# The attention maximum's ring: four single banks of PSUM become two pairs of banks

## The chip, the cores and the metric

The kernel runs on one core of one Trainium2 chip. The metric is the time of one execution on the device, in microseconds (us); the median of three runs stands for the kernel. Granted clock means TensorE's clock as the profile records it, as a share of 2.4 GHz: 0.50 is the lower level of 1.2 GHz, 1.00 the higher. PE is TensorE, DVE VectorE, ACT ScalarE, POOL GpSimd, SP the engine that issues the transfers.

## The reference, cut to what matters

The activations are 2 batches of 1024 rows of 128 values. Six sublayers follow each other, each behind a layer norm and added to the residual: a mixture of experts with capacity (0), the first attention (1), the same mixture again (2), a dense top-2 mixture (3), the second attention (4), and that mixture again (5). The change touches the two attentions.

```python
# sublayer 1, 16 heads of 8, 512 keys for each batch
q = relu(x @ Wq_w.T + Wq_b); k = relu(keys @ Wk_w.T + Wk_b); v = relu(values @ Wv_w.T + Wv_b)
score = einsum('bhsd,bhtd->bhst', qh, kh) / sqrt(8)
attn = softmax(score, axis=-1); a = einsum('bhst,bhtd->bhsd', attn, vh)
# sublayer 4, 16 heads of 8, causal over the batch's 1024 rows
q, k, v = split(x @ W_qkv); q = layernorm(q) * q_scale; k = layernorm(k) * k_scale
scores = where(future, finfo.min, einsum('bshd,bthd->bhst', q / sqrt(8), k))
attn = softmax(scores, axis=-1); out = einsum('bhst,bthd->bshd', attn, v) @ W_out
```

Only the softmax's maximum over the keys is computed in another shape by the change.

## The kernel before, in words

An attention is cut into 16 units. A unit (`attention_units`) is a batch b, a half c of 512 rows of it and a group g of 4 heads. In a unit every score is computed twice. The first time the rows lie on the partitions and the keys along the columns: PE multiplies 128 rows of one head by up to 512 keys into one PSUM bank (line 723), and DVE takes the maximum along the bank (line 1175, tile MX). Such a bank with its reduction is one item of the ring (`max_items`). The second time the keys lie on the partitions: PE multiplies 128 keys by the unit's rows, with three more rows of the operand that hold the negated maximum (line 753), ACT takes the exponential (line 850), and PE multiplies the result by the values (line 771). In the second attention POOL clears the masked triangle of a diagonal block after the exponential (line 500), and a matmul of a mask is added to every diagonal block of the first kind (line 726).

A unit of the first attention has 16 items of 512 columns. In the second attention a unit of half 0 has 11 and one of half 1 has 27, because the blocks end at the diagonal: per 128 rows the diagonal part is 128, 256, 384 or 512 columns wide, and a bank takes 4, 2, 1 or 1 heads of it.

When a unit's items are reduced, DVE turns MX into the negated maximum as three bf16 parts (lines 1187 to 1192, tile MP). PE transposes them (line 735, item T of the ring), DVE copies them out (line 1200), and SP moves them by a transfer into the operand's three last rows. The second matmuls of the unit wait for that.

The ring is `bank(m % 4)`, the four banks 0 to 3. PE waits before item m until DVE has freed item m - 4, and DVE waits for item m until PE has written it:

```python
def ring_bank():
    if m >= 4:
        pe.wait_ge(sm(f"mxfree{a}"), m - 3)
    return bank(m % 4)
```

The second matmuls use banks 4, 5 and 7 in turn, and the products with the values use bank 6, so neither is in the ring.

The order of everything is a list that `attention_plan` writes and that all engines walk. Its steps are M (an item of the maximum), T, E (a second matmul with its exponential), V (the four products with the values of one block of keys), O (ACT's copy of a unit's sums out of bank 6, line 859), Q (in the second attention, two transposes of normalised queries and keys through the ring), N and R (pieces of DVE's work on these), F (four pieces of a reciprocal of the denominators, line 1230 or 1232, after the last unit of a half) and Y (the output projection). The ring's steps are spread evenly over the E steps, so that the first E of unit u comes AHEAD_L0 or AHEAD_L1 ring steps behind the T of unit u. PE and DVE are in order: whatever stands behind a waiting instruction waits too.

## Time and profile before

| what | value |
|---|---|
| median of three runs | 884.7 us (884.23 to 893.1) |
| the profiled execution's own time | 876.65 us |
| its span, first to last instruction | 874.8 us |
| PE busy | 726.7 us, 83% |
| DVE busy | 669.7 us, 77% |
| ACT busy | 375.3 us, 43% |
| the ring's reductions on DVE (line 1175) | 560, 341.0 us |
| the ring's matmuls on PE (line 723) | 640, 227.9 us |

A busy time is the union of an engine's instructions over the span. A mean duration is longer than the distance between two starts, since the next instruction of DVE or PE begins before the one in front has ended. The first attention lies at about 82 to 327 us and its ring runs from 100.8 to about 297 us; the second attention's ring runs from about 493 to 766 us.

### The profile page before, as it was taken

The page shows a single profiled execution, that of the slowest core. Times are in us where ns is not written, and L with a number is a line of the kernel's source. Part 1 is how long each engine was busy: PE and PEld are TensorE (multiplying, and loading weights), DVE is VectorE, ACT ScalarE, POOL GpSimd, SP SyncE. Part 2 cuts the span into 40 slices and gives each one's busy share as a digit, 9 for nine tenths or more (in the row PEclk, how much of TensorE's full clock was granted, in tenths as well). Part 3 has the DMA queues.
Part 4 walks back from the last instruction along what each step waited for, and adds up shares of the span by engine and source line. Part 5 has one row for each costly group of instructions (what it writes and reads, how often), then busy time and mean ns, then how long its engine had stood idle before and what let it go on. Part 6 is the DMA issues. An engine that isn't in the chain of part 4 may idle for free.

```text
span 874.8 us, 12173 instructions
## 1 busy us (share of the span) xinstructions
PE 726.7 (83%) x3899; PEld 312.5 (36%) x3899; DVE 669.7 (77%) x1808; ACT 375.3 (43%) x777; POOL 117.1 (13%) x342
## 2 busy tenths in 40 slices
PE   3897699999999838889937479899999899984885
PEld 2555122222222205565414234333433333332542
DVE  7636589999999836356996899989866999515598
ACT  2311127777777733102005014536777656772100
POOL 8001301000010100000000003302224412221000
PEclk9755659999999976556978559969999999996698
DMA  4200302210000000000000513332200000000001
GB/s 125 73 1 0 90 1 84 84 58 23 14 13 10 12 13 0 1 12 0 1 0 1 144 56 98 104 97 62 62 8 9 17 11 8 8 8 7 0 1 48
DMA packets 20373, 29.83 MB, mean 34 GB/s; under 512 B 5539, under 2 KB 14003, under 8 KB 20307
## 3 DMA queue, kind: packets, MB, share of 16 engines
q1 hardware_dynamic: 20310, 29.06, 12.2%
q8 instruction: 31, 0.51, 0.2%
q14 instruction: 32, 0.26, 0.1%
HBM read 18.25 MB, written 6.16 MB: 28 GB/s over the span
## 4 chain that ended last, share of the span: by engine, by line
PE 48%; DVE 40%; issue 4%; ACT 3%; DMA 3%; SPq 1%; POOL 0%; DVEq 0%; ACTq 0%; POOLq 0%
DVE MX L1175 16%; PE PS L771 11%; PE PS L753 10%; PE PS L723 8%; DVE X L1070 6%; PE PS L523 3%; PE PS L599 3%; ACT PR L850 2%; DVE XD L1232 2%; PE PS L549 2%; PE PS L602 2%; PE PS L600 2%; PE PS L614 1%; PE PS L517 1%; DVE st L909 1%
## 5 line engine op out<-in xcount | busy, mean ns | idle before, releaser
L850 ACT ACTIVATE PR<-PS 128x512 f32<-128x512 f32 (+3 forms) x640 | 301.5, 539 | 210.0 <-PE PS L753 208.9
L1175 DVE TENSOR_REDUCE MX<-PS 128x1 f32<-128x512 f32 (+3 forms) x560 | 341.0, 665 | 52.3 <-PE PS L726 29.0
L723 PE MATMUL PS<-KSB,QSA 72*128 72x512 bf16 (+3 forms) x640 | 227.9, 382 | 41.4 <-DVE MX L1175 17.0
L753 PE MATMUL PS<-QSA,KSB 75*128 75x512 bf16 (+3 forms) x640 | 216.1, 363 | 7.6 <-ACT PR L850 6.3
L771 PE MATMUL PS<-PR,V 128*16 128x512 f32 (+3 forms) x1280 | 155.7, 554 | 3.5 <-ACT PR L850 1.3
L500 POOL TENSOR_SCALAR_AFFINE_SELECT PR<-PR 128x128 f32<-128x128 f32 x256 | 74.7, 300 | 425.7 <-ACT PR L850 421.7
L753 PEld LDWEIGHTS PS<-QSA,KSB 75*128 75x128 bf16 x640 | 60.2, 100 | 184.4 <-ACT PR L850 130.6
L723 PEld LDWEIGHTS PS<-KSB,QSA 72*128 72x128 bf16 x640 | 65.5, 103 | 115.4 <-DVE MX L1175 58.5
L798 ACT ACTIVATE XD<-PS 128x512 f32<-128x512 f32 x24 | 17.7, 764 | 155.2 <-PE PS L517 155.2
L1070 DVE SCALAR_TENSOR_TENSOR X<-PS,SEL,X 128x128 f32<-128x128 f32 x256 | 71.3, 344 | 3.1 <-PE PS L614 1.4
L614 PE MATMUL PS<-We,XD 128*128 128x512 f32 x128 | 66.5, 652 | 3.8 <-DVE X L1070 3.7
L517 PE MATMUL PS<-ident,XN 128*128 128x128 f32 x96 | 23.0, 410 | 44.9 <-DVE XN L919 44.9
L726 PE MATMUL PS<-maskb,identb 128*128 128x128 bf16 x256 | 54.9, 239 | 0.0
L1042 DVE SCALAR_TENSOR_TENSOR X<-PS,X 128x512 f32<-128x512 f32 x20 | 13.8, 688 | 46.4 <-PE PS L602 27.0
L771 PEld LDWEIGHTS PS<-PR,V 128*16 128x16 f32 x1280 | 23.2, 95 | 47.5 <-issue 21.9
L614 PEld LDWEIGHTS PS<-We,XD 128*128 128x128 f32 x128 | 24.0, 204 | 38.0 <-issue 21.1
L517 PEld LDWEIGHTS PS<-ident,XN 128*128 128x128 f32 x96 | 16.2, 185 | 52.3 <-DVE XN L919 48.0
L1232 DVE RECIPROCAL XD<-XD 128x128 f32<-128x128 f32 x20 | 18.9, 945 | 20.2 <-DMA XD<-OG 20.1
L726 PEld LDWEIGHTS PS<-maskb,identb 128*128 128x128 bf16 x256 | 27.5, 108 | 9.8 <-issue 2.2
L919 DVE TENSOR_SCALAR XN<-X,mvb,rsb 128x128 f32<-128x128 f32 x96 | 28.1, 402 | 0.4
L523 PEld LDWEIGHTS PS<-Wg,XD 128*128 128x128 f32 x128 | 27.8, 333 | 0.0
L523 PE MATMUL PS<-Wg,XD 128*128 128x8 f32 x128 | 27.3, 357 | 0.0
(179 smaller groups left out, 589.0 us busy)
## 6 DMA issues: line engine op xcount, KB each, us to landing
QSA<-scr_q SPq DMA_DIRECT2D x96, 96.0 KB
KSB<-scr_k SPq DMA_DIRECT2D x60, 96.0 KB
XD<-OG SPq DMA_DIRECT2D x128, 32.0 KB
scr_q<-XD SPq DMA_DIRECT2D x8, 384.0 KB, 3.6
scr_k<-XN SPq DMA_DIRECT2D x4, 384.0 KB, 4.2
X<-in_L_attn_queries SPq DMA_DIRECT2D x2, 512.0 KB, 3.8
out_x<-X SPq DMA_DIRECT2D x2, 512.0 KB, 2.6
We<-in_L_ffn_We SPq DMA_DIRECT2D x1, 512.0 KB
```

The costliest lines, as they stand in the source:

```text
L500: pool.affine_select(out=blk, in_=blk, compare_op=ALU.is_ge, fill=0.0, base=0, pattern=[[1, P]], channel_multiplier=-1).then_inc(sm("pmask ...
L517: pe.transpose(bank(q % 2)[:, (n % 4) * P:(n % 4 + 1) * P], XN[:, n, :], ident[:, :])\
L523: mm = pe.matmul(bank(2)[:, n * E:(n + 1) * E], XT[:, n * P:(n + 1) * P], Wg[:, :], start=True, stop=True)
L614: mm = pe.matmul(expert_bank(n, a), XT[:, n * P:(n + 1) * P], We[:, 4 * a:4 * a + 4, :].rearrange("p e o -> p (e o)"), start=True, stop=True)
L723: mm = pe.matmul(dst[:, o:o + w], QS[0:SHIFT_ROW, 2 * b + c, 4 * g + i, st * P:(st + 1) * P], keys_of(b, 4 * g + i, t0, w)[0:SHIFT_ROW], s ...
L726: mm = pe.matmul(dst[:, o + w - P:o + w], identb[:, :], maskb[:, :], start=False, stop=True)
L753: pe.matmul(score_bank(n)[:, 0:CH - off], keys_of(b, 4 * g + i, tt * P, P)[0:ROWS], QS[0:ROWS, 2 * b + c, 4 * g + i, off:CH], start=True, ...
L771: pe.matmul(bank(6)[32 * i:32 * i + 2 * DH, off:CH], Vof(b, tt)[:, 4 * g + i, :], PR[:, pv % NSLOT, off:CH], start=k2 == 0, stop=k2 == len ...
L850: act.activation(PR[:, n % NSLOT, off:CH], score_bank(n)[:, 0:CH - off], ACT.Exp)\
L1070: ins = dve.scalar_tensor_tensor(out=X[:, n, :], in0=expert_bank(n, e // 4)[:, (e % 4) * D:(e % 4 + 1) * D], scalar=SEL[:, n, e:e + 1], in ...
L1175: dve.tensor_reduce(MX[:, u % 2, t0 // CH, st, i0:i0 + nh], bank(m % 4)[:, 0:nh * w].rearrange("p (i t) -> p i t", i=nh), AX, ALU.max)\
L1232: link(dve.reciprocal(DEN[:, cols], DEN[:, cols]))
```

## The change: what it does

The ring's four banks become two places, `PS[0]` and `PS[1]`, each a pair of neighbouring banks. An item now fills a pair: two heads of 512 columns, or two of 384 (one at the start of each bank), or four of 256, or four of 128. One reduction on DVE covers them all and frees the pair with one signal. PE waits before item m until item m - 2 has been freed.

The first attention's reductions go from 256 to 128 (1024 columns each), the second's from 304 to 160; of the latter 16 are of 512 columns (4 of 128), 32 of 2 of 384, and 112 of 1024. The matmuls, the masks, the exponentials and the number of elements that DVE reduces stay as they were. T takes a pair for its 12 rows of 512 values; Q puts both of its transposes into one pair. The places of T, N and R, and AHEAD_L0 and AHEAD_L1, are halved with the items.

```diff
--- before.py
+++ after.py
@@ -32,7 +32,7 @@
 SHIFT_ROW = 9 * DH
 ROWS = SHIFT_ROW + 3
 NSLOT = 8
-AHEAD_L0, AHEAD_L1 = 8, 20
+AHEAD_L0, AHEAD_L1 = 4, 10
 
 
 STACK_BEHIND = {1: (4, 5), 2: (6, 7), 3: (8, 9), 4: (10, 11), 5: (12, 13), 6: (14, 15)}
@@ -65,11 +65,11 @@
     items = []
     for st in range(CH // P):
         if not causal or c == 1:
-            items += [(st, 0, CH, i, 1) for i in range(4)]
+            items += [(st, 0, CH, i, 2) for i in (0, 2)]
         if causal:
 
             w = P * (st + 1)
-            nh = {1: 4, 2: 2, 3: 1, 4: 1}[st + 1]
+            nh = 4 if w <= CH // 2 else 2
             items += [(st, c * CH, w, i, nh) for i in range(0, 4, nh)]
     return items
 
@@ -100,13 +100,14 @@
     for u, unit in enumerate(units):
         items = max_items(unit, causal)
         for n, item in enumerate(items):
-            if n == 6 and u >= 1:
+            if n == 3 and u >= 1:
                 at.append(len(ring))
                 ring.append(("T", u - 1))
-            if causal and u in (0, 2, 4) and len(items) - 9 <= n < len(items) - 1:
-                ring.append(("N", u // 2 + 1, n - (len(items) - 9)))
-            if causal and u in (1, 3, 5) and n < 8:
-                ring.append(("R", u // 2 + 1, n))
+            if causal and u in (0, 2, 4) and len(items) - 5 <= n < len(items) - 1:
+                at_n = n - (len(items) - 5)
+                ring += [("N", u // 2 + 1, 2 * at_n), ("N", u // 2 + 1, 2 * at_n + 1)]
+            if causal and u in (1, 3, 5) and n < 4:
+                ring += [("R", u // 2 + 1, 2 * n), ("R", u // 2 + 1, 2 * n + 1)]
             ring.append(("M", u, item))
         if u in (0, 2, 4):
             ring.append(("Q", u // 2 + 1))
@@ -264,6 +265,15 @@
 
         KS_PIECES = NH * TK // (2 * CH)
 
+        def ring_pair(m):
+
+            return PS[m % 2]
+
+        def place(w, i):
+
+            per_bank = CH // w
+            return i // per_bank * CH + i % per_bank * w
+
         def score_bank(n):
 
             return bank((4, 5, 7)[n % 3])
@@ -283,7 +293,7 @@
         block = ctx.enter_context(nc.Block())
 
         PLAN = [attention_plan(False), attention_plan(True)]
-        RING_ITEMS = [{"M": 1, "T": 1}, {"M": 1, "T": 1, "Q": 2}]
+        RING_ITEMS = [{"M": 1, "T": 1}, {"M": 1, "T": 1, "Q": 1}]
 
         def ring_steps(a):
             return [st for st in PLAN[a] for _ in range(RING_ITEMS[a].get(st[0], 0))]
@@ -293,7 +303,7 @@
             return ring_base(a) + ring_steps(a).index(("T", u))
 
         def ring_base(a):
-            return 2 * a
+            return a
 
         N_CONST = 4 + 1 + 1 + E
 
@@ -675,21 +685,21 @@
                 pv = 0
                 diags = 0
 
-                def ring_bank():
-                    if m >= 4:
-                        pe.wait_ge(sm(f"mxfree{a}"), m - 3)
-                    return bank(m % 4)
+                def free_pair():
+                    if m >= 2:
+                        pe.wait_ge(sm(f"mxfree{a}"), m - 1)
+                    return ring_pair(m)
 
                 def transpose_qk(c):
 
                     nonlocal m
                     pe.wait_ge(sm("qkn"), 8 * (c + 1))
+                    dst = free_pair()
                     for w in range(2):
-                        dst = ring_bank()
                         for t in range(4):
-                            mm = pe.transpose(dst[:, t * P:(t + 1) * P], RAW[:, 4 * c + t, w, :], ident[:, :])
-                        mm.then_inc(sm(f"mxp{a}"), 1)
-                        m += 1
+                            mm = pe.transpose(dst[:, w * CH + t * P:w * CH + (t + 1) * P], RAW[:, 4 * c + t, w, :], ident[:, :])
+                    mm.then_inc(sm(f"mxp{a}"), 1)
+                    m += 1
 
                 if a == 1:
                     transpose_qk(0)
@@ -716,10 +726,10 @@
                         if stacked < step[1]:
                             stacked = step[1]
                             pe.wait_ge(sm(f"stack_{stacked % 8}"), 96 * a + (48, 96)[a] * (stacked // 8 + 1))
-                        dst = ring_bank()
+                        dst = free_pair()
                         diag = a == 1 and t0 == c * CH
                         for i in range(i0, i0 + nh):
-                            o = (i - i0) * w
+                            o = place(w, i - i0)
                             mm = pe.matmul(dst[:, o:o + w], QS[0:SHIFT_ROW, 2 * b + c, 4 * g + i, st * P:(st + 1) * P],
                                            keys_of(b, 4 * g + i, t0, w)[0:SHIFT_ROW], start=True, stop=not diag)
                             if diag:
@@ -730,7 +740,7 @@
 
                         u = step[1]
                         pe.wait_ge(sm(f"mp{a}"), u + 1)
-                        dst = ring_bank()[0:12, 0:CH // 2].bitcast(BF16)
+                        dst = free_pair()[0:12, 0:CH // 2].bitcast(BF16)
                         for st in range(4):
                             mm = pe.transpose(dst[:, st * P:(st + 1) * P], MP[:, u % 2, st, :], identb[:, :])
                         mm.then_inc(sm(f"mxp{a}"), 1)
@@ -1097,12 +1107,11 @@
                     nonlocal m
                     if c >= 1:
                         dve.wait_ge(sm("parts1"), 2 * c)
-                    for w in range(2):
-
-                        dve.wait_ge(sm(f"mxp{a}"), m + 1)
-                        dve.tensor_scalar(QF1[:, w, :], bank(m % 4), (qsc, ksc)[w][:, 0:1],
-                                          (float(DH) ** -0.5, 1.0)[w], ALU.mult, ALU.mult).then_inc(sm(f"mxfree{a}"), 1)
-                        m += 1
+                    dve.wait_ge(sm(f"mxp{a}"), m + 1)
+                    link(dve.tensor_scalar(QF1[:, 0, :], ring_pair(m)[:, 0:CH], qsc[:, 0:1], float(DH) ** -0.5, ALU.mult, ALU.mult))
+                    dve.tensor_scalar(QF1[:, 1, :], ring_pair(m)[:, CH:2 * CH], ksc[:, 0:1], 1.0, ALU.mult, ALU.mult)\
+                        .then_inc(sm(f"mxfree{a}"), 1)
+                    m += 1
                     return m
 
                 def split_piece(c, i, scaled, before):
@@ -1172,8 +1181,9 @@
                     if step[0] == "M":
                         _, u, (st, t0, w, i0, nh) = step
                         dve.wait_ge(sm(f"mxp{a}"), m + 1)
-                        dve.tensor_reduce(MX[:, u % 2, t0 // CH, st, i0:i0 + nh],
-                                          bank(m % 4)[:, 0:nh * w].rearrange("p (i t) -> p i t", i=nh), AX, ALU.max)\
+                        pitch = w if w <= CH // 2 else CH
+                        scores = ring_pair(m)[:, 0:nh * pitch].rearrange("p (i t) -> p i t", i=nh)[:, :, 0:w]
+                        dve.tensor_reduce(MX[:, u % 2, t0 // CH, st, i0:i0 + nh], scores, AX, ALU.max)\
                             .then_inc(sm(f"mxfree{a}"), 1)
                         m += 1
                         if step[2] != max_items(units[u], a)[-1]:
@@ -1197,7 +1207,7 @@
                         dve.wait_ge(sm(f"mxp{a}"), m + 1)
                         if u >= 2:
                             dve.wait_ge(sm(f"mrow{a}_{u % 2}"), 16 * (u // 2))
-                        dve.tensor_copy(MT[:, u % 2, :], bank(m % 4)[0:12, 0:CH // 2].bitcast(BF16))\
+                        dve.tensor_copy(MT[:, u % 2, :], ring_pair(m)[0:12, 0:CH // 2].bitcast(BF16))\
                             .then_inc(sm(f"mxfree{a}"), 1)
                         m += 1
                     elif step[0] == "N":
```

On PE the matmuls come in another order. The rows below are PE's in the middle of the first attention, from behind the last item of one unit on: in the changed kernel up to the next unit's third pair, before up to its fifth bank. L723 (L733 in the changed kernel) is a matmul of the ring, L753 (L763) a second matmul, L771 (L781) a product with the values, and L735 (L745) is T; PS is PSUM, and in brackets stand the semaphores waited for: mxfree0 is the ring's free place, p0 an exponential, stack_2 a transfer. Before:

```order
L753 MATMUL PS<-QSA,KSB 128x512 [waits p0]
L723 MATMUL PS<-KSB,QSA 128x512 [waits mxfree0,stack_2]
L753 MATMUL PS<-QSA,KSB 128x512 [waits p0]
L723 MATMUL PS<-KSB,QSA 128x512 [waits mxfree0]
L753 MATMUL PS<-QSA,KSB 128x512 [waits p0]
L723 MATMUL PS<-KSB,QSA 128x512 [waits mxfree0]
L771 MATMUL PS<-PR,V 16x512 [waits p0,og0]
L771 MATMUL PS<-PR,V 16x512 x3
L753 MATMUL PS<-QSA,KSB 128x512 [waits p0]
L723 MATMUL PS<-KSB,QSA 128x512 [waits mxfree0]
```

And in the changed kernel:

```order
L763 MATMUL PS<-QSA,KSB 128x512 [waits p0] x2
L733 MATMUL PS<-KSB,QSA 128x512 [waits mxfree0,stack_2]
L733 MATMUL PS<-KSB,QSA 128x512
L781 MATMUL PS<-PR,V 16x512 [waits p0,og0]
L781 MATMUL PS<-PR,V 16x512 x3
L763 MATMUL PS<-QSA,KSB 128x512 [waits p0] x2
L733 MATMUL PS<-KSB,QSA 128x512 [waits mxfree0]
L733 MATMUL PS<-KSB,QSA 128x512
L763 MATMUL PS<-QSA,KSB 128x512 [waits p0]
L733 MATMUL PS<-KSB,QSA 128x512 [waits mxfree0]
L733 MATMUL PS<-KSB,QSA 128x512
```

Before, one matmul of the ring stood between two second matmuls, each with its own wait for a bank. Now two second matmuls stand together and then two of the ring, of which the first waits for a pair; at the end of these rows two items have only one second matmul between them, and a product with the values follows.

On DVE the rows below are those of a unit in which pieces of the reciprocal fall (L1230, L1240 in the changed kernel), from behind the chain of one unit to the chain of the next. L1175 (L1186) is the reduction, L1200 (L1210) the copy of T, L1188 (L1198) the first instruction of the chain. Before:

```order
L1175 TENSOR_REDUCE MX<-PS 128x1 [waits mxp0,mp0]
L1175 TENSOR_REDUCE MX<-PS 128x1 [waits mxp0] x5
L1200 COPY KSB<-PS 12x512 [waits mrow0_0,mxp0]
L1230 RECIPROCAL XD<-XD 128x128
L1175 TENSOR_REDUCE MX<-PS 128x1 [waits mxp0] x4
L1230 RECIPROCAL XD<-XD 128x128
L1175 TENSOR_REDUCE MX<-PS 128x1 [waits mxp0] x6
L1188 TENSOR_SCALAR MP<-MX 128x4x4 [waits mxfree0]
```

And in the changed kernel:

```order
L1186 TENSOR_REDUCE MX<-PS 128x2 [waits mxp0,mp0]
L1186 TENSOR_REDUCE MX<-PS 128x2 [waits mxp0] x2
L1240 RECIPROCAL XD<-XD 128x128
L1210 COPY KSB<-PS 12x512 [waits mrow0_0,mxp0]
L1186 TENSOR_REDUCE MX<-PS 128x2 [waits mxp0]
L1240 RECIPROCAL XD<-XD 128x128
L1186 TENSOR_REDUCE MX<-PS 128x2 [waits mxp0] x4
L1198 TENSOR_SCALAR MP<-MX 128x4x4 [waits mxfree0]
```

Three reductions of 1024 columns stand ahead of the copy where six of 512 stood, and one now stands between the copy and the second piece where four stood. The first piece of the reciprocal has moved from behind the copy to ahead of it.

## Rows read from the trace of the kernel before

**Rows 1.** The page, part 4: the chain that ended last, share of span by line.

```profile
DVE MX L1175 16%; PE PS L771 11%; PE PS L753 10%; PE PS L723 8%; DVE X L1070 6%; PE PS L523 3%; PE PS L599 3%; ACT PR L850 2%; DVE XD L1232 2%; PE PS L549 2%; PE PS L602 2%; PE PS L600 2%; PE PS L614 1%; PE PS L517 1%; DVE st L909 1%
```

**Rows 2.** Windows: us, busy (xcount) by engine, granted clock, DMA share, GB/s.

```profile
118.00:131.00 13.00, 13.00 (x41) 3.35 (x40) 9.54 (x19) 5.97 (x10) 0.00 (x0) 0.50 0.01 1
172.60:220.90 48.30, 46.87 (x273) 13.75 (x272) 46.94 (x89) 35.49 (x68) 2.53 (x2) 1.00 0.14 41
...
560.00:600.00 40.00, 36.57 (x196) 12.28 (x194) 35.70 (x66) 17.19 (x36) 5.76 (x18) 0.77 0.27 77
...
675.00:735.00 60.00, 54.59 (x390) 19.29 (x389) 57.45 (x109) 35.26 (x84) 18.11 (x64) 0.97 0.04 11
```

**Rows 3.** Groups by form, DVE: name, shape, count | busy us, mean ns | idle.

```profile
L1175 DVE TENSOR_REDUCE MX<-PS 128x1 f32<-128x512 f32 x448 | 279.6, 680 | 39.3 <-PE PS L723 21.0 <-PE PS L726 16.6
...
L1175 DVE TENSOR_REDUCE MX<-PS 128x1 f32<-128x384 f32 x64 | 33.3, 548 | 6.7 <-PE PS L726 6.5
```

**Rows 4.** Timeline of ACT, copies of a unit's sums: start, us, line.

```profile
172.61 0.60 ACT L859 ACTIVATE OG<-PS 128x512 f32<-128x512 f32 x1 [0.66 <-PE PS L771]
185.03 0.60 ACT L859 ACTIVATE OG<-PS 128x512 f32<-128x512 f32 x1 [1.47 <-PE PS L771]
197.72 0.60 ACT L859 ACTIVATE OG<-PS 128x512 f32<-128x512 f32 x1 [1.68 <-PE PS L771]
209.33 0.60 ACT L859 ACTIVATE OG<-PS 128x512 f32<-128x512 f32 x1 [0.66 <-PE PS L771]
220.93 0.60 ACT L859 ACTIVATE OG<-PS 128x512 f32<-128x512 f32 x1 [0.66 <-PE PS L771]
```

**Rows 5.** Timeline of DVE in the first attention: start us, us, line, form.

```profile
227.08 0.95 DVE L1230 RECIPROCAL XD<-XD 128x128 f32<-128x128 f32 x1
227.95 2.41 DVE L1175 TENSOR_REDUCE MX<-PS 128x1 f32<-128x512 f32 x4
...
247.48 0.17 DVE L1188 TENSOR_SCALAR MP<-MX 128x16 bf16<-128x16 f32 x1
...
248.31 3.68 DVE L1175 TENSOR_REDUCE MX<-PS 128x1 f32<-128x512 f32 x6
252.02 0.42 DVE L1200 COPY KSB<-PS 12x512 bf16<-12x512 bf16 x1
252.47 6.29 DVE L1175 TENSOR_REDUCE MX<-PS 128x1 f32<-128x512 f32 x10
```

**Rows 6.** Timeline of PE and DVE in the first attention.

```profile
231.14 3.61 DVE L1175 TENSOR_REDUCE MX<-PS 128x1 f32<-128x512 f32 x6
...
231.83 0.39 PE L723 MATMUL PS<-KSB,QSA 72*128 72x512 bf16 x1 [0.64 <-DVE MX L1175]
...
261.97 0.33 PE L735 MATMUL PS<-identb,MP 128*12 128x128 bf16 x3
262.09 0.62 PE L771 MATMUL PS<-PR,V 128*16 128x512 f32 x3
...
264.47 0.38 PE L753 MATMUL PS<-QSA,KSB 75*128 75x512 bf16 x1
264.69 0.38 PE L723 MATMUL PS<-KSB,QSA 72*128 72x512 bf16 x1
265.00 1.05 PE L771 MATMUL PS<-PR,V 128*16 128x512 f32 x8
265.98 0.39 PE L753 MATMUL PS<-QSA,KSB 75*128 75x512 bf16 x1
```

**Rows 7.** Timeline where the first attention starts, PE then DVE.

```profile
100.08 11.01 PE L723 MATMUL PS<-KSB,QSA 72*128 72x512 bf16 x20 [8.13 <-DMA QSA<-scr_q]
...
100.77 9.66 DVE L1175 TENSOR_REDUCE MX<-PS 128x1 f32<-128x512 f32 x16 [8.76 <-PE PS L723]
```

**Rows 8.** Timeline of PE near the diagonal, with the mask's matmuls.

```profile
711.82 0.22 PE L726 MATMUL PS<-maskb,identb 128*128 128x128 bf16 x1
711.87 0.38 PE L723 MATMUL PS<-KSB,QSA 72*128 72x512 bf16 x1
```

## The prediction

> **What bounds the kernel now.** I read the chain of waits first. DVE's reductions of the ring, line 1175, are its largest part with 16% of the span, ahead of three groups of matmuls with 11, 10 and 8% [rows 1]: the chain runs over both engines in turn. The windows show why. Four units of the first attention take 48.3 us, and PE is busy for 46.87 of them, DVE for 46.94 [rows 2]. Two full engines are coupled by the ring, so what counts is how much one may lag before the other stops.
>
> ACT's copies of a unit's sums mark the units [rows 4]. Without a piece of the reciprocal a unit takes 11.60 us (209.33 to 220.93). With two pieces it takes 12.42 and 12.69 (172.61 to 185.03 to 197.72), 12.55 in the mean. 11.60 is PE's own rate, and the longer ones are DVE's.
>
> Steps on DVE: six reductions of 512 columns take 3.68, one lasts 0.68, so starts are (3.68 - 0.68) / 5 = 0.60 apart [rows 3, 5]. The chain behind a unit's last item takes 248.31 - 247.48 = 0.83, the copy of T 252.47 - 252.02 = 0.45, a piece of the reciprocal 227.95 - 227.08 = 0.87 [rows 5]. Steps on PE [rows 6]: a matmul of 512 columns 264.69 - 264.47 = 0.22; a V step 265.98 - 265.00 = 0.98, and 0.09 more ahead of it (265.00 - 264.69 is 0.31), so 1.07; T 0.12 (261.97 to 262.09) with the same 0.09, 0.21. Handing over costs nothing to DVE's side of PE's wait: the reduction of 231.14 ends at 231.82, and PE's waiting matmul starts at 231.83. A ring matmul lasts 0.38, and I take 0.03 for DVE to follow, an estimate.
>
> **The cost of a reduction.** 384 columns last 548 ns and 512 last 680 [rows 3], which is 1.03 ns a column. So 1024 columns last 0.68 + 0.53 = 1.21 us, and starts are 0.60 + 0.53 = 1.13 apart. A merged instruction saves 2 x 0.60 - 1.13 = 0.07 us. There are 560 - 288 = 272 fewer, 19 us of DVE's time. This is the gain if all of it were on the path; none of it is if PE stays the bound, so its bounds are 19 and 0.
>
> **What the coarser ring adds.** From PE's issue of a pair until DVE has freed it: 0.22 + 0.38 + 0.03 = 0.63, then 1.21. Before, DVE had three more banks, 1.8 us, behind the one in work; now it has one pair, 1.13. A V step alone takes 1.07 of PE. I call a unit's last pair of the maximum b, the one ahead of it a, the next unit's three pairs c, d, e, and behind T stand f, g, h, in the order that PE's and DVE's rows of the changed kernel show. Four legs close a cycle of one unit:
> - b is issued, DVE reduces it, runs the chain, reduces c, and only then may PE issue e: 0.63 + 1.21 + 0.83 + 1.21 = 3.88. PE alone would be there after 0.44 + 0.44 + 0.44 + 1.07 + 0.44 + 0.44 + 0.22 = 3.49.
> - PE goes from e to g: e 0.44, E 0.22, V 1.07, E 0.22, T 0.21, two E 0.44, f 0.44, E 0.22, V 1.07, E 0.22 = 4.55.
> - a may be issued when g is free: 0.63 + 1.21 = 1.84.
> - PE goes from a to b: 0.44 + 1.07 + 0.44 = 1.95.
>
> The sum is 12.22 against 11.60, 0.62 a unit. With two pieces of the reciprocal DVE is late from b on: 0.63 + 1.21 + 0.83, c, d and e 3.39, a piece 0.87, T 0.45, f 1.13, a piece 0.87, g 1.21, and 1.95 back to b = 12.54, as before (12.55). Seven full units have no piece (the second to fourth, and two in each of the next two fours) and five have two: 7 x 0.62 = 4.3 us. At the start DVE is the bound: PE's first matmul is at 100.08 and DVE's at 100.77 [rows 7]; a pair comes 0.43 later at the low clock, and eight merged instructions ahead of the first chain and three behind it save 11 x 0.07: 0.3 less. The first attention: **+4.0 us**.
>
> **The second attention.** Here the merges near the diagonal give the same 0.07 each. A mask's matmul costs 0.05 on PE (711.87 - 711.82) [rows 8].
> - In units of half 1 PE is the bound. Leg one there: the last pair with its masks 0.74, then 1.21, a chain with one more instruction 0.83 + 0.21, and 1.21 = 4.20. PE alone: 0.54 + 0.44 + 0.44 + 1.07 + 0.44 + 0.44 + 0.44 = 3.81. That is 0.39 in five units (the fifth to seventh, thirteenth and fourteenth): +1.9.
> - In the fourth and twelfth unit 14 items are crowded into 16 E steps and DVE is the bound; the windows that hold them have DVE at 35.70 of 40 and 57.45 of 60 [rows 2]. With a V step between two pairs PE's next is ready after 0.44 + 0.22 + 1.07 + 0.22 + 0.63 = 2.58, DVE has work for 2.18: 0.4 idle, four times, and about 0.5 more at T, less 13 x 0.07: +1.2 each, +2.4.
> - Ahead of the first E step the ring is DVE's alone, 29 banks that become 16 items: 13 x 0.07, -0.9.
> - The rest (the second step of normalising, Q's two transposes in one pair instead of two banks, DVE's one signal fewer) I cost at nothing. What hides it is that each engine has slack in the units between; without that cover it is one wait of up to 1.21 us at each of three Q steps.
>
> Together **+3.4 us**. The bounds of the two attentions are -19 us (all merges on the path, no wait) and +16: a wait of 0.4 or so at each of the 40 or so V steps that follow directly on a pair.
>
> **The sum.** 876.65 + 4.0 + 3.4 = 884.1 in terms of the profiled execution. The median of the runs shown stands 8.05 above that one, so I forecast 884.7 + 7.4 = **892.1 us**.
>
> **Rivals.**
> 1. **Faster: DVE was the bound wherever it is in the chain.** 16% of 874.8 is 140 us, 233 reductions; 272/560 of them merged is 113, by 0.07 = 7.9: 876.8 us. For it: DVE hardly idles in the steady units. Against: 11.60 is PE's rate, and leg one needs the pair that is not there. Chance 0.12.
> 2. **Faster by more: the fixed part counts whole.** A duration of 680 ns holds 680 - 528 = 152 ns that no column explains. If an instruction saved this, 113 x 0.15 = 17: 867.7 us. Against: starts are 0.60 apart, so all but 0.07 of it is covered by the neighbour already. Chance 0.04. The Trainium skill (VectorE: DVE Perf Modes, the section on the fixed extra latency per instruction) gives 120 cycles at 0.96 GHz for a PSUM source and advises large tiles; an estimate by it is 0.125 a merge, 14 us and 870.6. The row of starts speaks against it.
> 3. **The waits are swallowed.** An E burst or the chain lands where the other engine waits anyway, and gain and loss meet: 882 to 887. Chance 0.17.
> 4. **Slower: PE's clock falls.** PE now waits at two places of every unit. From 560 to 600 us, where PE waited for DVE, the granted clock was 0.77, and from 118 to 131 it was 0.50 although PE was busy throughout; in the steady units it was 1.00 [rows 2]. At 1.2 GHz PE's steps double. If a tenth of some 175 us of steady first attention fell there, 17.5 us would do 8.75 us of work: 892.1 + 8.7 = 900.8 us. It decides as soon as the granted clock in 140 to 290 us is below 0.95. Chance 0.11. The Trainium skill (TensorE: Matmul & The Clock Gate, the section on the failure mode of psum-queue depth-cycling) tells of a kernel whose clock swung because PE idled briefly between groups of matmuls while cycling through banks. The steady rows here do not show it at the present waits.
> 5. **The merge saves nothing**, as a reduction over two banks costs what two do. Then legs one and three are 3 x 0.15 longer in seven units: 895 us. Chance 0.06.
>
> **How the numbers follow.** My forecast has 0.50; its own range is 887 to 899, as a matmul more or less in a leg, or T elsewhere, moves it. The range over all reaches down to rival 1 and up to rival 4: 876 to 903, with about 0.2 left out. About 1% is what a measurement can tell, so the bounds are 875.9 and 893.5. Faster: rival 2 and half of rival 1, 0.10. Slower: rivals 4 and 5 and 0.22 of my forecast's 0.50, 0.39. The rest, 0.51, is within 1%.
>
> **What would show it.** A mean of 1.21 us for a reduction of 1024 columns, starts 1.13 apart where nothing waits. Copies of a unit's sums about 12.2 apart without the reciprocal's pieces and 12.5 with them. PE's waits for DVE's reductions at two places a unit, behind c's and g's reductions; DVE idle for several tenths of a us a unit where it had none. The ring's reductions fall from 341 to some 322 us busy. I am wrong if units come in 11.60 again, if the granted clock in the steady stretch changes, or if the second attention moves by more than the first.

## The result and the profile after

The changed kernel takes **906.1 us** in the median of four runs (900.12 to 911.67), the kernel before 884.5 beside it (880.34 to 893.1). The ratio is 1.023, with a 95% interval of 1.013 to 1.033: slower, though whether by more than 2% the interval leaves open. It is outside my range, whose upper end was 903. The profiled execution is the quickest of the four, 900.12 us with a span of 898.4, so it is compared with the 876.65 and 874.8 of before. The page, part 1 (busy time and share) and part 4 (the chain by line):

```profile
PE 736.0 (82%) x3899; PEld 312.8 (35%) x3899; DVE 655.1 (73%) x1536; ACT 379.4 (42%) x777; POOL 117.7 (13%) x342
...
DVE MX L1186 17%; PE PS L781 12%; PE PS L763 9%; PE PS L733 8%; DVE X L1080 6%; PE PS L533 3%; PE PS L609 3%; ACT PR L860 2%; DVE XD L1242 2%; PE PS L612 2%; PE PS L610 2%; PE PS L624 1%; PE PS L527 1%; DVE st L919 1%; PE PS L736 1%
```

DVE is busy for 655.1 us, 14.6 less than before, and still the ring's reductions hold as much of the chain as before, 17% where they had 16 [rows 1]. DVE works less and the kernel waits more. The reductions did become what I had worked out. By form (count | busy us, mean ns | idle ahead):

```profile
L1186 DVE TENSOR_REDUCE MX<-PS 128x2 f32<-128x1024 f32 x224 | 265.4, 1218 | 64.6 <-PE PS L733 44.1 <-PE PS L736 19.5
```

1218 ns for 1024 columns. A run of three lasts 3.49, so starts are (3.49 - 1.22) / 2 = 1.135 apart against 2 x 0.60 for two of 512 [rows 3, 5]. All 288 are busy for 323.4 us, where the 560 had 341.0.

The first attention, by ACT's copies of a unit's sums:

```profile
187.87 0.60 ACT L869 ACTIVATE OG<-PS 128x512 f32<-128x512 f32 x1 [1.13 <-PE PS L781]
...
200.61 0.60 ACT L869 ACTIVATE OG<-PS 128x512 f32<-128x512 f32 x1 [1.13 <-PE PS L781]
...
213.27 0.60 ACT L869 ACTIVATE OG<-PS 128x512 f32<-128x512 f32 x1 [1.06 <-PE PS L781]
...
225.94 0.60 ACT L869 ACTIVATE OG<-PS 128x512 f32<-128x512 f32 x1 [1.06 <-PE PS L781]
```

12.74 with pieces of the reciprocal (187.87 to 200.61), 12.66 and 12.67 without, where [rows 4] has 12.55 in the mean and 11.60. From the ring's first reduction to the sixteenth copy it takes 223.0 us where it took 214.2, **+8.8**; I had forecast +4.0.

One cycle in the middle of it, the timeline of PE and DVE (start, us, engine, line, form, [idle before <- releaser]). L733 is the ring's matmul, L763 a second matmul, L745 T, L1186 the reduction and L1198 the chain behind a unit's last pair:

```profile
264.30 0.60 PE L733 MATMUL PS<-KSB,QSA 72*128 72x512 bf16 x2
...
264.93 1.22 DVE L1186 TENSOR_REDUCE MX<-PS 128x2 f32<-128x1024 f32 x1 [0.39 <-PE PS L733]
...
266.19 0.17 DVE L1198 TENSOR_SCALAR MP<-MX 128x16 bf16<-128x16 f32 x1
...
267.03 3.49 DVE L1186 TENSOR_REDUCE MX<-PS 128x2 f32<-128x1024 f32 x3
...
268.31 0.11 PEld L733 LDWEIGHTS PS<-KSB,QSA 72*128 72x128 bf16 x2 [0.60 <-DVE MX L1186]
268.31 0.60 PE L733 MATMUL PS<-KSB,QSA 72*128 72x512 bf16 x2
...
270.05 0.39 PE L763 MATMUL PS<-QSA,KSB 75*128 75x512 bf16 x1
...
270.37 0.39 PE L745 MATMUL PS<-identb,MP 128*12 128x128 bf16 x4
...
270.69 0.60 PE L763 MATMUL PS<-QSA,KSB 75*128 75x512 bf16 x2
...
273.08 0.60 PE L733 MATMUL PS<-KSB,QSA 72*128 72x512 bf16 x2
...
273.72 3.49 DVE L1186 TENSOR_REDUCE MX<-PS 128x2 f32<-128x1024 f32 x3 [0.73 <-PE PS L733]
...
275.00 0.60 PE L733 MATMUL PS<-KSB,QSA 72*128 72x512 bf16 x2 [0.23 <-DVE MX L1186]
...
276.96 0.60 PE L733 MATMUL PS<-KSB,QSA 72*128 72x512 bf16 x2
```

The pairs b, e, g, a and the next b are issued at 264.30, 268.31, 273.08, 275.00 and 276.96. PE waits ahead of e (0.60) and of a (0.23), each time for a reduction.

The windows (us, busy (xcount) of PE, PEld, DVE, ACT, POOL, granted clock, DMA share, GB/s) of the steady first attention, and of the second attention's start:

```profile
140.00:290.00 150.00, 143.92 (x802) 39.10 (x801) 132.23 (x161) 107.61 (x200) 8.62 (x8) 1.00 0.13 37
502.00:542.40 40.40, 34.40 (x173) 16.65 (x172) 33.70 (x63) 7.72 (x20) 5.49 (x18) 0.52 0.32 85
```

The clock stays at 1.00 in the steady part, and is 0.52 for the 40 us ahead of the second attention's first copy (0.62 before). From that attention's first reduction to its sixteenth copy it takes 317.6 us where it took 303.0, **+14.6** (forecast +3.4). +8.8 and +14.6 are 23.4, the whole of 900.12 - 876.65 = 23.5. The +14.6 is held against one of the quickest traces of the old second attention: the same code took up to 313.4 us in other traces, as shown further down.

### The profile page after: what moved, and what is told of

Same layout as the page of the kernel before. It is cut to its first block, busy times and chain, and to the rows that moved or that the text cites. A ratio compares the mean times of both kernels' runs of the same rounds, so it can differ in the third digit from the quotient of the medians.

```text
span 898.4 us, 11901 instructions
## 1 busy us (share of the span) xinstructions
PE 736.0 (82%) x3899; PEld 312.8 (35%) x3899; DVE 655.1 (73%) x1536; ACT 379.4 (42%) x777; POOL 117.7 (13%) x342
## 3 DMA queue, kind: packets, MB, share of 16 engines
q1 hardware_dynamic: 20310, 29.06, 11.8%
## 4 chain that ended last, share of the span: by engine, by line
PE 48%; DVE 41%; issue 4%; ACT 3%; DMA 2%; SPq 1%; POOL 0%; DVEq 0%; ACTq 0%; POOLq 0%
DVE MX L1186 17%; PE PS L781 12%; PE PS L763 9%; PE PS L733 8%; DVE X L1080 6%; PE PS L533 3%; PE PS L609 3%; ACT PR L860 2%; DVE XD L1242 2%; PE PS L612 2%; PE PS L610 2%; PE PS L624 1%; PE PS L527 1%; DVE st L919 1%; PE PS L736 1%
## 5 line engine op out<-in xcount | busy, mean ns | idle before, releaser
L860 ACT ACTIVATE PR<-PS 128x512 f32<-128x512 f32 (+3 forms) x640 | 305.8, 539 | 228.2 <-PE PS L763 223.6
L1186 DVE TENSOR_REDUCE MX<-PS 128x2 f32<-128x1024 f32 (+3 forms) x288 | 323.4, 1159 | 86.4 <-PE PS L733 44.1
L733 PE MATMUL PS<-KSB,QSA 72*128 72x512 bf16 (+3 forms) x640 | 197.3, 386 | 52.0 <-DVE MX L1186 26.2
L763 PE MATMUL PS<-QSA,KSB 75*128 75x512 bf16 (+3 forms) x640 | 199.3, 367 | 9.3 <-ACT PR L860 7.5
L781 PE MATMUL PS<-PR,V 128*16 128x512 f32 (+3 forms) x1280 | 156.7, 562 | 4.2 <-ACT PR L860 1.7
L763 PEld LDWEIGHTS PS<-QSA,KSB 75*128 75x128 bf16 x640 | 54.9, 100 | 189.3 <-ACT PR L860 136.0
L733 PEld LDWEIGHTS PS<-KSB,QSA 72*128 72x128 bf16 x640 | 61.7, 105 | 130.9 <-DVE MX L1186 63.5
L781 PEld LDWEIGHTS PS<-PR,V 128*16 128x16 f32 x1280 | 21.6, 95 | 58.0 <-ACT PR L860 24.9
```

The source lines that it names most:

```text
L733: mm = pe.matmul(dst[:, o:o + w], QS[0:SHIFT_ROW, 2 * b + c, 4 * g + i, st * P:(st + 1) * P], keys_of(b, 4 * g + i, t0, w)[0:SHIFT_ROW], s ...
L763: pe.matmul(score_bank(n)[:, 0:CH - off], keys_of(b, 4 * g + i, tt * P, P)[0:ROWS], QS[0:ROWS, 2 * b + c, 4 * g + i, off:CH], start=True, ...
L781: pe.matmul(bank(6)[32 * i:32 * i + 2 * DH, off:CH], Vof(b, tt)[:, 4 * g + i, :], PR[:, pv % NSLOT, off:CH], start=k2 == 0, stop=k2 == len ...
L860: act.activation(PR[:, n % NSLOT, off:CH], score_bank(n)[:, 0:CH - off], ACT.Exp)\
L1186: dve.tensor_reduce(MX[:, u % 2, t0 // CH, st, i0:i0 + nh], scores, AX, ALU.max)\
```

## The experiments

All ratios are to the kernel before, from runs on the same chip, with their 95% intervals in brackets. The edits are shown shortened, against the kernel before. Most kernels change one attention and leave the other as it was. `MODE` says for each attention how the ring works: "bank" is the kernel before, "pair" the changed kernel, "split" the changed kernel's plan with each item's heads put into four single banks of their own (a wait, a signal and a reduction for each), "halves" the plan of before on pairs (an even head takes the pair, the odd one is written beside it, and one reduction follows). In these kernels L762 is the ring's matmul, L794 a second matmul, L776 T, L812 a V step, L1230 the reduction and L900 the copy of a unit's sums.

### One attention at a time

**pair_first** and **pair_second** make the change in one attention alone.

```diff
-AHEAD_L0, AHEAD_L1 = 8, 20
+MODE, AHEAD = ("pair", "bank"), (4, 20)      # pair_first
+MODE, AHEAD = ("bank", "pair"), (8, 10)      # pair_second
```

> Pairs of banks in the first attention alone; the second is as before. Lag theory (with two places PE and DVE stop for each other in every unit, wherever the clock stands): units of the first attention 12.66 and 12.74 us apart as in the changed kernel, in all +9 us, ratio 1.010. Clock theory (the added time is mostly TensorE's clock, lower from 490 us on for reasons outside the ring): the first attention still +9, since its clock did not change. Both expect the second attention to take what it took before, within 2 us.

> Pairs of banks in the second attention alone. Lag theory: some 5 us of waits of PE and DVE for each other, spread over the units, ratio 1.006, with the clock as before. Clock theory: the pairs' ring leaves PE idle longer ahead of the first exponentials, the clock stays at its lower level for some 12 us longer there and some 24 us longer in all, and the time is +14 us, ratio 1.016, of which 8 come between the first and the fourth unit's copies.

pair_first: ratio 1.0149 (1.0094 to 1.0203), and units of 12.66 and 12.73 as in the changed kernel. Its second attention, which was to stay within 2 us, took 310.3 us for 303.0, although its code is that of before; the granted clock over it was 0.87 for 0.91. pair_second: 1.0142 (1.0102 to 1.0183), near the 1.016 of the clock theory and above the 1.006 of the lag theory. Its second attention is the changed kernel's, behind a first attention of the old kind. DVE's first reduction, and the first and fifth copy:

```profile
493.74 0.69 DVE L1230 TENSOR_REDUCE MX<-PS 128x4 f32<-128x512 f32 x1 [2.44 <-PE PS L765]
```

```profile
533.82 0.62 ACT L900 ACTIVATE OG<-PS 128x512 f32<-128x512 f32 x1
...
617.75 0.62 ACT L900 ACTIVATE OG<-PS 128x512 f32<-128x512 f32 x1
```

617.75 - 493.74 = 124.0 us to the fifth copy, where the changed kernel has 124.4 and the kernel before 114.2:

```profile
493.19 1.29 DVE L1175 TENSOR_REDUCE MX<-PS 128x4 f32<-128x512 f32 x2 [3.00 <-PE PS L726]
```

```profile
533.17 0.60 ACT L859 ACTIVATE OG<-PS 128x512 f32<-128x512 f32 x1
...
607.41 0.62 ACT L859 ACTIVATE OG<-PS 128x512 f32<-128x512 f32 x1
```

So each attention loses on its own account, and the losses add up within their intervals (1.5 and 1.4% against 2.3%). The second's does not come from how the first one ended.

### What in the first attention costs it: the order, the merged instruction or the coarse ring

**split_first** has the changed kernel's order on PE with reductions of 512 columns in four single banks. **halves_first** has the order of before with pairs and reductions of 1024.

```diff
+MODE, AHEAD = ("split", "bank"), (4, 20)     # split_first
+for st, t0, w, i0, nh in banks_of(a, step[2]):   # one item becomes its banks
+    dve.wait_ge(sm(f"mxp{a}"), m + 1)
+    dve.tensor_reduce(MX[...], bank(m % 4)[...], AX, ALU.max).then_inc(sm(f"mxfree{a}"), 1)
```

```diff
+MODE, AHEAD = ("halves", "bank"), (8, 20)    # halves_first
+if i % 2 == 0:
+    dst = free_pair()
+mm = pe.matmul(dst[:, i % 2 * CH:i % 2 * CH + w], ...)
+if i % 2 == 1:
+    mm.then_inc(sm(f"mxp{a}"), 1)
```

> First attention: PE's order is that of the changed kernel, two ring matmuls together, but each goes to a bank of its own in a ring of four, with a signal and a reduction of 512 columns of its own, as before. Second attention as before. Order theory: the loss stays, units 12.7 us, ratio 1.010. Lag theory: the loss goes, units of 11.6 us without and 12.5 with pieces of the reciprocal, ratio 1.00 (0.998 to 1.004).

> First attention: the ring is two pairs and DVE's reductions cover 1024 columns, as in the changed kernel, but PE's order is that of before: one matmul of the ring between two second matmuls, the first of a pair waits for the pair. Second attention as before. Order theory (the bursts of two second matmuls and two ring matmuls cost the time): units back at 11.6 to 12.6 us, ratio 1.00. Lag theory: two places stay two places, and a pair is now held for another 0.2 us while it is written, so units take 12.7 us or more, ratio 1.010 to 1.015.

split_first: ratio 1.0066 (1.0015 to 1.0116). ACT's copies:

```profile
213.58 0.60 ACT L900 ACTIVATE OG<-PS 128x512 f32<-128x512 f32 x1 [0.69 <-PE PS L812]
...
225.65 0.60 ACT L900 ACTIVATE OG<-PS 128x512 f32<-128x512 f32 x1 [0.69 <-PE PS L812]
...
238.40 0.60 ACT L900 ACTIVATE OG<-PS 128x512 f32<-128x512 f32 x1 [1.14 <-PE PS L812]
```

12.07 without pieces and 12.75 with them. The order alone, with the ring as deep as before, costs 0.47 of the 1.06 that a unit of the changed kernel lost. Where, PE's timeline shows:

```profile
263.90 0.86 PE L794 MATMUL PS<-QSA,KSB 75*128 75x512 bf16 x2
...
269.30 0.39 PE L776 MATMUL PS<-identb,MP 128*12 128x128 bf16 x4
...
269.62 0.60 PE L794 MATMUL PS<-QSA,KSB 75*128 75x512 bf16 x2
```

Two second matmuls that stand together last 0.86 where 0.60 is usual (the pair at 269.62): the second one waits 0.26 for a bank that ACT still reads. And T between second matmuls starts 0.32 ahead of the next one, where it took 0.12 [rows 6]; with a longer second matmul ahead of it that is another 0.2. The other 0.60 of the 1.06 appears only when the banks become pairs. The two parts don't lie side by side in the changed kernel, though: its 0.86 stands at 264.73, ahead of the wait for e, so that wait takes it in, and of the order's price only T's part is left in the cycle. With pieces the order gives 12.75 and the pairs nothing on top.

halves_first: ratio 1.0219 (1.0178 to 1.0259), copies:

```profile
218.98 0.60 ACT L900 ACTIVATE OG<-PS 128x512 f32<-128x512 f32 x1 [1.28 <-PE PS L812]
...
231.90 0.60 ACT L900 ACTIVATE OG<-PS 128x512 f32<-128x512 f32 x1 [1.28 <-PE PS L812]
...
245.07 0.60 ACT L900 ACTIVATE OG<-PS 128x512 f32<-128x512 f32 x1 [1.53 <-PE PS L812]
```

12.92 without pieces and 13.16 (and 13.17) with them, worse than the changed kernel in both. With the old order a second matmul stands between the two halves of a pair, so a pair is held longer, which fits. The new order is thus no fault of the change that one could take out: with pairs the old order is worse.

### Is it the ring's depth

**three_banks_first** takes one of the four single banks away from the kernel before, and **five_banks_first** gives it a fifth, which the second matmuls lose. **ahead6_first** has pairs but lets the first second matmul of a unit come six items behind T instead of four.

```diff
-dst = bank(m % 4)
+dst = bank(m % 3)                            # three_banks_first, wait for item m - 3
+dst = bank((0, 1, 2, 3, 7)[m % 5])           # five_banks_first, wait for item m - 5
-return bank((4, 5, 7)[n % 3])
+return bank((4, 5)[n % 2])                   # five_banks_first
+MODE, AHEAD = ("pair", "bank"), (6, 20)      # ahead6_first
```

> The kernel before with three single banks in the first attention's ring instead of four: DVE has two reductions, 1.2 us, behind the one in work, about what one pair gives (1.13 us), with PE's order and the reductions of 512 columns untouched. If what counts is how far PE may be ahead, units without the reciprocal go from 11.60 to 11.9 or more and those with it from 12.55 to 12.8 or more. If it is the order or the size of an item that costs, they stay at 11.60 and 12.55.

> The other direction: first attention with single banks and five places (a bank taken from the second matmuls, which keep two). If the ring's depth were still worth something at four, units with pieces of the reciprocal fall from 12.55 towards 12.1 (the mean of DVE's work over four units). If two banks for the second matmuls are too few, as PE then waits for the exponentials, units take more than 12.1 throughout. Second attention as before.

> First attention: pairs as in the changed kernel, but the first second-matmul of a unit comes 6 ring items behind T instead of 4. In PE's order no two items now stand with one second matmul between them right behind the chain's two reductions. Cycle theory (the period is the cycle of four legs through both engines; two of its four stalls are at places that this order opens): units without a piece of the reciprocal 12.1 to 12.4 us instead of 12.66, with two pieces 12.5 to 12.7. Depth theory (two places cost the same wherever the items stand): 12.66 and 12.74 as before. Second attention as before.

three_banks_first: ratio 1.0063 (1.0034 to 1.0091), copies:

```profile
214.06 0.60 ACT L900 ACTIVATE OG<-PS 128x512 f32<-128x512 f32 x1 [0.87 <-PE PS L812]
...
226.20 0.60 ACT L900 ACTIVATE OG<-PS 128x512 f32<-128x512 f32 x1 [0.87 <-PE PS L812]
...
239.21 0.60 ACT L900 ACTIVATE OG<-PS 128x512 f32<-128x512 f32 x1 [0.86 <-PE PS L812]
```

12.14 and 13.01. Three single banks with PE's order untouched cost 0.54 without pieces and 0.46 with them (13.01 against 12.55). So what the two engines may lag behind each other is worth half a microsecond a unit, whatever the shape of an instruction. Three banks hold 1.5 pairs' columns, and in units without pieces they cost about what the pairs cost over split_first (0.54 and 0.60).

five_banks_first: 1.0104 (1.0054 to 1.0154), 12.63 in units of both kinds. The fifth bank bought nothing that could be seen. Units above 12.1 are what I had named as the sign that two banks are too few for the second matmuls. PE does wait 0.31 us for an exponential in one such unit; the rest of the 1.03 us is not accounted for. Whether a deeper ring is quicker than four banks stays open: the kernel already uses all eight banks.

ahead6_first: 1.0099 (1.0048 to 1.0149), copies:

```profile
204.14 0.60 ACT L900 ACTIVATE OG<-PS 128x512 f32<-128x512 f32 x1 [1.38 <-PE PS L812]
...
216.96 0.60 ACT L900 ACTIVATE OG<-PS 128x512 f32<-128x512 f32 x1 [1.14 <-PE PS L812]
...
229.48 0.60 ACT L900 ACTIVATE OG<-PS 128x512 f32<-128x512 f32 x1 [1.13 <-PE PS L812]
...
242.25 0.60 ACT L900 ACTIVATE OG<-PS 128x512 f32<-128x512 f32 x1 [1.38 <-PE PS L812]
```

12.82, 12.52 and 12.77. If my cycle were the cause in just its places, moving the second matmuls away from them should have given 12.1 to 12.4. The mean of the two units without pieces is 12.67, as before the shift: the waits moved to other places of PE and kept their sum. My four legs describe how the coarse ring's wait comes about in this order, and not a collision that another order avoids.

### The second attention's first units

**split_second** has the new plan with four single banks there, **ahead14_second** pairs with a lead of 14 items instead of 10.

```diff
+MODE, AHEAD = ("bank", "split"), (8, 10)     # split_second
+MODE, AHEAD = ("bank", "pair"), (8, 14)      # ahead14_second
```

> Second attention: PE's order and the plan are those of the changed kernel, but each bank has its own place in a ring of four and its own reduction, as before. First attention as before. Ring theory (two places are too few where DVE's work is dense): the four intervals between the first five units' copies sum to 74 to 76 us, as with single banks, against 84 with pairs. Order theory: the sum stays at 82 to 84 us, since it is the plan with fewer, unequal items that places them badly.

> Second attention with pairs, its first second-matmul 14 ring items behind T instead of 10. Near the diagonal 10 items of the new kind hold about 18 of the old banks, where 20 were ahead. If the loss in the first units is too short a lead, the sum of the four first intervals falls from 84 to below 80 us. If it is the ring's two places it stays within 2 us of 84.

split_second: ratio 1.003 (0.9991 to 1.007).

```profile
488.33 0.69 DVE L1230 TENSOR_REDUCE MX<-PS 128x4 f32<-128x512 f32 x1 [2.49 <-PE PS L765]
```

```profile
523.54 0.62 ACT L900 ACTIVATE OG<-PS 128x512 f32<-128x512 f32 x1
...
608.06 0.62 ACT L900 ACTIVATE OG<-PS 128x512 f32<-128x512 f32 x1
```

The first copy comes after 35.2 us, where both other kernels take 40, and the fifth after 119.7. From the first to the fifth it is 84.5, as with pairs (84.1; 74.2 before), which by my test speaks for the plan. But this one trace had a lower clock there, 0.74 for 0.80 with pairs and 0.86 before, and the runs say otherwise: the new plan on single banks costs at most 0.7% of the kernel, pairs 1.4% (pair_second), and the two intervals do not meet. So the larger part of the second attention's loss comes only with the pairs.

ahead14_second: 1.032 (1.0263 to 1.0377), 84.6 from the first to the fifth copy, the fifth copy after 123.7 us and the rest up to the sixteenth in 209.7, where the changed kernel has 193.2. The short lead isn't the cause; with a longer one the later part takes 16 us more, part of it perhaps the clock's (0.90 for 0.98).

How much the clock alone can do, the kernels with an edit in the first attention alone show, since their second attention is the code of before. From its first reduction to its sixteenth copy it took 302.3 us in split_first, 310.0 to 311.0 in pair_first, halves_first, three_banks_first and ahead6_first, and 313.4 in five_banks_first, where the kernel before had 303.0. From the first to the fifth copy, the windows of the kernel before, of five_banks_first (single banks too) and of the changed kernel:

```profile
533.17:607.41 74.24, 67.26 (x415) 24.40 (x414) 68.95 (x134) 36.13 (x85) 18.68 (x63) 0.86 0.34 93
```

```profile
539.84:618.98 79.14, 71.69 (x416) 25.47 (x414) 70.30 (x136) 36.63 (x85) 18.71 (x62) 0.78 0.32 88
```

```profile
542.36:626.48 84.12, 71.63 (x430) 26.61 (x428) 69.42 (x97) 36.11 (x86) 19.25 (x64) 0.80 0.30 82
```

Single banks take 79.1 us at a mean clock of 0.78, pairs 84.1 at 0.80. So at least 5.0 of the 9.9 us by which these four units grew are not the low clock's, and some of the rest is: the same code took 74.2 at 0.86, 76.5 in four traces at 0.82 and 79.1 at 0.78. In the changed kernel PE waits there for reductions of the ring 15 times, 8.7 us in all; in the kernel before it is 13 times and 3.7 us. Behind the fifth copy the clock was 0.98 in the kernel before and in the changed one, so 193.2 against 188.8 is a fair comparison; with 0.93 or 0.94 the code of before took 194.6 to 195.4.

**small_r_banks** and **small_r_pair_second** let each of the eight R pieces of a half (24 in all) work on 8 of its 512 columns, on the old ring and on pairs, so that R costs DVE almost nothing (the queries and keys of later halves are then incomplete). The new plan puts R's pieces two by two.

```diff
-src, dst = QF1[:, i // 4, :], PARTS[i // 4]
+src, dst = QF1[:, i // 4, 0:8], PARTS[i // 4][:, :, 0:8]
```

> The kernel before, with the 24 pieces of splitting queries and keys in the second attention (step R) done on 8 of their 512 columns, so each takes 0.1 to 0.2 us of DVE instead of 0.68; the rest of the parts keeps old values, the output is not the reference's. It is the base for the next run: from the ring's first reduction to the fifth unit's copy it takes up to 14 us less than 114.

> The same with pairs in the second attention. Bunching theory (the changed kernel does R two at a time, 1.4 us in a row, and a ring of two places runs dry or full meanwhile): the pairs' excess from the ring's first reduction to the fifth unit's copy falls from 9 us to less than 4. Ring theory (two places with long chains and dense items, whatever stands between): it stays at 7 us or more.

Ratios 0.9981 (0.9899 to 1.0062) and 1.0128 (1.0048 to 1.0208). DVE's first reduction and the fifth copy on single banks, then on pairs:

```profile
492.23 1.29 DVE L1230 TENSOR_REDUCE MX<-PS 128x4 f32<-128x512 f32 x2 [2.04 <-PE PS L765]
```

```profile
598.43 0.62 ACT L900 ACTIVATE OG<-PS 128x512 f32<-128x512 f32 x1
```

```profile
492.65 0.69 DVE L1230 TENSOR_REDUCE MX<-PS 128x4 f32<-128x512 f32 x1 [1.91 <-PE PS L765]
```

```profile
610.60 0.62 ACT L900 ACTIVATE OG<-PS 128x512 f32<-128x512 f32 x1
```

106.2 us against 118.0: pairs are 11.8 behind, no less than the 9.8 to 10.2 with full R. So it is not R's bunching that costs the time. PE's clock differs between the two, though: low for some 42 us of the stretch on banks and some 73 on pairs (an estimate from the mean clock, of which 0.80 means 40% of the time at the lower level). In the full kernels it is about 51 before and 72 after. The low clock goes with the loss, but ahead14_second doesn't fit a loss that it alone sets: it reaches the fifth copy after 123.7 us with only 58 of it, where split_second takes 119.7 with 72.

**double_banks** and **double_pair_second** issue every ring matmul of the first units twice (two units of the first attention, six of the second), to keep PE busy and see whether the clock rises earlier.

```diff
+if step[1] < (2, 6)[a]:
+    pe.matmul(dst[:, o:o + w], ..., start=True, stop=True)
 mm = pe.matmul(dst[:, o:o + w], ..., start=True, stop=not diag)
```

> The kernel before; every ring matmul of the first two units of the first attention and of the first six of the second is issued twice into the same place, so that PE works in what were its waits there. The result does not change. Clock theory: the granted clock rises earlier in both attentions and stays up from 500 to 590 us, where it was low for 65 us; the second attention gets up to 8 us shorter. If PE's matmuls were the bound there, it gets longer, by 0.2 us for each of some 160 doubled matmuls, up to 30 us.

> The same doubling with pairs in the second attention. Clock theory: with the clock up in both, pairs cost the second attention less than 6 us over single banks instead of 14. Lag theory: they still cost 10 us or more over the kernel with the same doubling and single banks.

Ratios 1.0123 (1.0065 to 1.0181) and 1.0275 (1.0205 to 1.0345). In the first attention the clock did not rise earlier: from 112 to 140 us PE is busy for 28.0 of 28.0 us on single banks and has 0.60, where the kernel before had 0.65. From the second attention's first reduction to its first copy it was 0.67 on single banks (0.62 before) and 0.64 on pairs (0.53 in pair_second). Up to the fifth copy pairs still take 136.7 us against 126.7, which fits the lag theory's 10 us or more. Over the whole attention the two traces differ by 6.1 us, with the single banks at the lower clock behind the fifth copy (0.89 for 0.95), and the ratios by 1.5%, so the clock theory's less than 6 us did not come. One stretch compares the two at the high clock, which the window of pairs shows (single banks had 1.00 there too), with the first and third copy on single banks and on pairs:

```profile
540.00:575.00 35.00, 31.83 (x255) 15.09 (x254) 29.23 (x46) 17.03 (x42) 11.54 (x38) 1.00 0.42 117
```

```profile
542.11 0.60 ACT L904 ACTIVATE OG<-PS 128x512 f32<-128x512 f32 x1 [0.18 <-PE PS L816]
...
567.94 0.60 ACT L904 ACTIVATE OG<-PS 128x512 f32<-128x512 f32 x1 [0.34 <-PE PS L816]
```

```profile
544.16 0.59 ACT L904 ACTIVATE OG<-PS 128x512 f32<-128x512 f32 x1
...
573.58 0.59 ACT L904 ACTIVATE OG<-PS 128x512 f32<-128x512 f32 x1
```

25.83 us on single banks, of which PE is busy for 25.59, and 29.42 on pairs, with PE busy for 26.56: 3.6 us with the clock the same, and with more work on PE than the kernels proper have. Without the doubling the same two units differ by 29.28 - 22.86 = 6.4. So part of the loss in these units is the ring's and the plan's own, and the low clock can make up the rest: single banks took 28.0 us for the same two units in five_banks_first, at 0.76.

## Why the prediction was wrong, point by point

- **The price of a reduction: right.** 1.218 us for 1.21, 1.135 apart for 1.13, 323.4 us busy for 322. The Trainium skill (VectorE: DVE Perf Modes, the section on the fixed extra latency per instruction) gives 120 cycles for a PSUM source, an estimate of 0.125 us a merge. The durations come near it, as 2 x 680 - 1218 = 142 ns, but what a merge takes off the engine is less: the trace's (341.0 - 323.4) / 272 is 0.065.
- **The cycle and its places: right, three sizes off.** Leg one is 4.01 for 3.88: 0.63, 1.26, 0.84 and 1.28, since from a reduction's end it is 0.04 to the chain's first instruction and 0.06 to PE's next matmul, which I took as nothing. Leg two is 4.77 for 4.55: from the second matmul ahead of T to the one behind it PE takes 270.69 - 270.05 = 0.64, where I had 0.22 + 0.21. Legs three and four are 1.92 and 1.96 for 1.84 and 1.95, the 0.08 again behind a reduction. The sum is 12.66 for 12.22.
- **The step that failed in the first attention** is the size of that cycle's terms: 0.62 a unit became 1.06, of which T between two long matmuls is 0.21 and the handovers behind reductions some 0.2. With it fails the sentence that 11.60 is PE's own rate, held against the new order as if that order were free. It isn't: 12.07 with the ring as deep as before. Seven units lost 7.9 us (two of them 1.30 each, the others 1.06 in the mean) for the 4.3 forecast.
- **Units with pieces: missed.** They were to stay at 12.54; they take 12.73 and 12.74, +1.1 in five. split_first has 12.75, so this is the order's part. The last three intervals add 1.2 more, and the first copy comes 1.4 earlier (forecast 0.3): 7.9 + 1.1 + 1.2 - 1.4 = 8.8.
- **The second attention: the step that failed worst** is that up to the fifth copy I expected no more than -0.9 ahead of the first second matmul and +1.2 in one crowded unit. The start won nothing (40.3 for 40.0), and the four units behind it lost 9.9: 14.04, 8.82, 25.67 and 25.71 became 16.30, 12.98, 27.36 and 27.48. From the fifth copy to the sixteenth it is 193.2 for 188.8, +4.4, about what the terms there said (five times 0.39 and one crowded unit, 3.2). I had a price for the steady units and applied none of it where the plan is not steady: PE waits there for the ring's reductions 5.0 us longer than before, and the clock is lower (0.80 for 0.86), which no term of mine held.
- **Rival 4 (the clock falls) had the wrong place.** Its test, a clock below 0.95 from 140 to 290 us, came out 1.00, with PE busy for 143.92 of 150 us. In the second attention's start the low clock does last longer, and there it is part of the loss. The Trainium skill (TensorE: Matmul & The Clock Gate, the section on psum-queue depth-cycling) tells of a clock that swings as PE idles briefly between groups while it cycles through banks. The steady part here does not show that with two waits a unit; the second attention's start, with 34.40 of 40.40 busy and 0.52, does not contradict it.
- **Rivals 1, 2 and 5 are out**: no time came back, and the merge saves its 0.07. **Rival 3**, that the waits are swallowed, is out too.
- **From the profiled execution to the median** I added 8.05, as before. The changed kernel's profiled execution is 6.0 below its median, so the forecast's 884.1 for it stands against 900.1, and the misses are 4.8 and 11.2 us in the two attentions. The 8.05 itself looks like the old second attention's clock: its trace of 303.0 us is a quick one, and five of six traces of the same code took 7 to 10 us more. As no trace shows a median execution of the kernel before, this stays an argument.

**What stays open**: how the ten microseconds in the second attention's first units divide between the ring's waits, the plan and the low clock. At least 5.0 of them are not the clock's, by one trace of each kernel; at the high clock 3.6 us of 6.4 remained in the first two units, in kernels that do more work. Whether the longer waits are what keeps the clock low wasn't tested apart, and what makes it rise when it does wasn't found. No kernel tried here is clearly quicker than the kernel before.

## What to carry to other kernels

When two engines are both nearly full and share a ring, count its depth in time of work and not in banks before making its instructions larger: here the merge won 0.07 us each, and one place less of lag cost half a microsecond a unit. Price the new order of the feeding engine apart from the ring, with its small operations and its second consumer, since in the first attention 0.47 of 1.06 us a unit came with the order alone. And price the start of a stage, where nothing is steady, by its own rows.

## What the runs showed of the hardware

- A reduction from PSUM over two banks costs 1.05 ns for each further column, (1218 - 680) / 512, where within one bank it is 1.03, and only 0.065 us less than two of them back to back.
- T, four transposes of 12 columns, costs PE 0.12 us behind a V step, and some 0.4 between two matmuls of 512 columns.
- A PE that is busy all the time can stay at the low clock: 13.00 us of 13.00 at 0.50 [rows 2], and 28.0 of 28.0 at a mean of 0.60 in double_banks.
- The same code can take 302.3 to 313.4 us by the clock it is granted: the old second attention, at a mean clock of 0.91 and 0.90 in the two quickest traces and 0.86 or 0.87 in the five others.
- The changed kernel's four runs go from 900.1 us at a mean clock of 0.826 to 911.7 at 0.809, so a difference of under 1% needs several runs of each kernel.
